# Skip term written by ScalarE as the first addend of the state sum, product with the gate on GpSimd

## The chip, the cores and the metric

The kernel runs on one core of a Trainium2 chip. The metric is the device time of one execution in microseconds (us). Before the change it is 14584.36 us, the median of three runs (14581.27 to 14587.92).

## What is computed

The reference is a network of four residual stages on 32 images of 56x56 pixels and 64 channels: a 3x3 convolution, a mixture of 8 experts, a Mamba block that scans each image column, and a second mixture of experts. The change lies in the Mamba block. Cut to its core:

```python
xc = silu(conv(x W_in_x));  z = x W_in_z
dt = softplus(...);  dA = exp(dt * A[:, s]);  dBu = dt * xc * B[s]      # for each of 16 states s
h_s[t] = dA * h_s[t-1] + dBu                                             # scan over the 56 pixels of a column
y = sum_s h_s * C[s]                                                     # the state sum
y = y + xc * D_skip                                                      # the skip term
y = y * silu(z)                                                          # the gate
out = rms_norm(y W_out) + residual
```

## The kernel before

All 32 images run through a software pipeline of three stages: F (convolution and first experts of the next image), M (scan of this image) and B (output of the Mamba block and second experts of the image before). A pass of the steady loop handles one image in M and takes some 450 us. It is cut into 128 ticks, and a schedule written out by hand (`ticks()`, L63) says which job each engine runs in which tick; every engine takes its jobs strictly in that order and waits on semaphores.

M splits an image into 8 chunks of 448 or 336 columns (`CHUNKS`); each has 16 states, so tick t belongs to chunk k = t // 16 and state s = t % 16. In tick t VectorE (DVE) makes the product of the state before with its C row (`product`, L1131, into one of four `state` buffers), forms dBu (L1143) and runs the scan (L1146). The C row comes as `rows_b`, a broadcast DMA that SyncE (SP) issues (`rows_in`, L556) in a queue it shares with the loads of the experts' masks (`mask_in`, L584); a mask load waits until GpSimd has weighed an earlier expert unit (`weighed`). TensorE broadcasts the B row (L1344) in the same queue as the experts' products.

GpSimd (POOL) adds the products into `ysum` (`accumulate`, L688, two buffers for alternate chunks). State 0 has no instruction of its own: the one for state 1 adds the two state buffers. In the same queue GpSimd weighs the experts' hidden layers (L696), runs large layer-norm steps on 112x1792 elements (L626 among others) and forms dt (L656 to L673).

Two ticks after a chunk's end (`post_gate`, tick 16(k+1)+2; for the last chunk tick 2 of the next pass) VectorE adds the skip term (L1156) and multiplies by the gate (L1159) in place; the semaphore `y_done` tells that the chunk's sum is finished. TensorE's `post_out` (L1363) reads it eight ticks later, for the last chunk in the same tick, and ScalarE's `pre_in` (L835) of the chunk after next waits for it one tick later, since it overwrites `xc` and `zg`. ScalarE (ACT) prepares the next chunk's `xc`, `zg`, `dt` and the decays dA (L889, from tick 14 of the chunk before); these wait for GpSimd's `dt_done` (L669, tick 12).

Other lines named below: L1022 adds the convolution's result to x, L1092 an expert sum to x, L1045 the router's logits (all DVE, from TensorE's banks); L1323 is the z part of `pre_in` on TensorE, L1307 the transposes ahead of L1092, L742 (ACT) the squares and L968 (DVE) the sums of a layer norm.

Of the kernel before, what the change touches and what calls it, by code (L numbers as in the profile page):

```python
# [62 lines left out]
def ticks():  # L63
# [20 lines left out]
    for k in range(NCH):  # L84
# [11 lines left out]
        put(p + 12, st, "pre_dt", k)  # L96

# [169 lines left out]
def build(nc, x, conv_w, conv_b, gate_w, gate_b, W1, b1, W2, b2, W_in, dconv_w, dconv_b, W_xproj, W_dt, b_dt,  # L267
          A_log, D_skip, W_out, ln_w, router_w, w1, bb1, w2, bb2, out):
    with ExitStack() as ctx:
# [123 lines left out]
        for n in ("x_exp", "z_exp", "x_log", "z_log", "x_sig", "z_sig", "xc_done", "z_done", "bc_hi", "bc_rest", "bc_mid", "bc_done",  # L393
                  "dt_abs", "dt_relu", "dt_exp", "dt_done",
                  "dtx_done", "y_skip", "y_done", "out_copied", "r_squared", "r_summed"):
# [5 lines left out]
        sem("acc_done", NCH * (S - 1))  # L401
# [192 lines left out]
        def _(pool):  # L594
# [80 lines left out]
            def accumulate(a, t):  # L675

                k, s = divmod(t, S)
                if s == 0:
                    return
                n = cols(k)[-1]  # L680
                pool.wait_ge(*nth("g_done", a, t + 1))
                if s == 1:
                    pool.wait_ge(*nth("out_copied", a, k - 1))
                    before = state[:, (t - 1) % NST, :n]
                else:
                    pool.wait_ge(*nth("acc_done", a, k * (S - 1) + s - 1))
                    before = ysum[:, k % 2, :n]
                TT(ysum[:, k % 2, :n], before, state[:, t % NST, :n], ALU.add).then_inc(sems["acc_done"], 1)  # L688
# [8 lines left out]

            def core(body, a, k, s):
# [3 lines left out]
            def core_tail(body, a):  # L702
# [3 lines left out]
                         expert_weigh=expert_weigh, core=core, core_tail=core_tail)  # L706
# [4 lines left out]
        def _(act):  # L711
# [170 lines left out]

            def decay(body, a, k, s):
# [8 lines left out]
            def post_out(body, a, k):  # L892
                wh, j0, n, _ = cols(k)
                bank = shared(body, "post_out", k)
                if k == 0:
# [10 lines left out]
                         pre_log=pre_log, pre_mid=pre_mid, decay=decay, post_out=post_out)  # L906
# [9 lines left out]
        def _(dve):  # L916
# [203 lines left out]
            def product(a, t):  # L1120
# [3 lines left out]
                if old >= 0:  # L1124
                    dve.wait_ge(*nth("acc_done", a, old // S * (S - 1) + max(old % S, 1)))
                else:
                    dve.wait_ge(*nth("acc_done", a, old % S - (S - 1)))
# [24 lines left out]
            def post_gate(body, a, k):  # L1152

                n, b = cols(k)[-1], k % 2
                dve.wait_ge(*nth("acc_done", a, (k + 1) * (S - 1)))
                dve.scalar_tensor_tensor(out=ysum[:, b, :n], in0=xc[:, b, :n], scalar=dskip[:, :], in1=ysum[:, b, :n],  # L1156
                                         op0=ALU.mult, op1=ALU.add).then_inc(sems["y_skip"], 1)
                dve.wait_ge(*nth("y_skip", a, k + 1))
                dve.tensor_tensor(ysum[:, b, :n], ysum[:, b, :n], zg[:, b, :n], ALU.mult).then_inc(sems["y_done"], 1)  # L1159

# [244 lines left out]
```

## Time and profile before

| | before |
|---|---|
| median of three runs | 14584.36 us |
| the profiled execution | 14578.06 us, span 14576.1 us |
| busy: DVE / POOL / PE / ACT | 77% / 67% / 59% / 56% |
| mean granted TensorE clock | 0.696 |
| post_gate on DVE, L1156 and L1159, 256 each | 449.6 + 174.9 us |
| accumulate on POOL, L688, 3584 + 256 | 3651.3 + 261.1 us |

The page gives busy time by engine over the span, which averages over ticks with different limits; the timeline of a stretch gives for each instruction its start, its duration and, in brackets, the idle time of its engine just ahead of it with what ended it. The duration of an instruction includes time in which it is held up after its start: L1156 takes between 0.54 and 4.76 us. All timelines below are of one steady pass, from 6998 to 7441 us, in which post_gate runs at 7004.67, 7068.35, 7132.56, 7190.67, 7238.40, 7286.78, 7343.50 and 7391.86 us.

### The profile page before, as it was taken

The page shows a single profiled execution, that of the slowest core. Times are in us where ns is not written, and L with a number is a line of the kernel's source. Part 1 is how long each engine was busy: PE and PEld are TensorE (multiplying, and loading weights), DVE is VectorE, ACT ScalarE, POOL GpSimd, SP SyncE. Part 2 cuts the span into 40 slices and gives each one's busy share as a digit, 9 for nine tenths or more (in the row PEclk, how much of TensorE's full clock was granted, in tenths as well). Part 3 has the DMA queues.
Part 4 walks back from the last instruction along what each step waited for, and adds up shares of the span by engine and source line. Part 5 has one row for each costly group of instructions (what it writes and reads, how often), then busy time and mean ns, then how long its engine had stood idle before and what let it go on. Part 6 is the DMA issues. An engine that isn't in the chain of part 4 may idle for free.

```text
span 14576.1 us, 164632 instructions
## 1 busy us (share of the span) xinstructions
PE 8576.6 (59%) x29383; PEld 3324.5 (23%) x29383; DVE 11267.6 (77%) x16877; ACT 8148.3 (56%) x15252; POOL 9716.7 (67%) x8859
## 2 busy tenths in 40 slices
PE   4566555665555655566555656555565555655555
PEld 2222222222222222222222222222222222222221
DVE  3877777777787777877777777778777787777886
ACT  3555555555555555555555555555555555655564
POOL 4666667666666666677666766666666667666675
PEclk7666667676766777667666766766676677766766
DMA  3444444544445443444444454444544444443443
GB/s 72 107 119 106 102 104 113 118 109 103 107 103 123 112 107 101 106 120 113 108 104 101 117 120 105 106 106 106 122 109 106 102 107 121 110 108 103 103 122 92
DMA packets 993603, 1575.67 MB, mean 108 GB/s; under 512 B 320400, under 2 KB 723008, under 8 KB 992320
## 3 DMA queue, kind: packets, MB, share of 16 engines
q1 hardware_dynamic: 992320, 1562.62, 43.8%
q14 instruction: 973, 7.97, 0.2%
q8 instruction: 310, 5.08, 0.1%
HBM read 1498.01 MB, written 64.23 MB: 107 GB/s over the span
## 4 chain that ended last, share of the span: by engine, by line
DVE 29%; issue 22%; PE 20%; POOL 10%; ACT 10%; DMA 4%; SPq 2%; DVEq 1%; POOLq 1%; ACTq 0%
DVE pB L1146 8%; PE pH L1280 6%; DVE pB L1143 6%; POOL hid L696 4%; DVE state L1131 4%; PE pY L1297 3%; POOL ysum L688 3%; PE pM L1332 3%; ACT dA L889 2%; ACT hid L815 2%; DMA rows_b<-rows_d 2%; DMA xin<-in_x_dram 2%; POOL lo L656 1%; DVE ysum L1156 1%; PE pB L1344 1%
## 5 line engine op out<-in xcount | busy, mean ns | idle before, releaser
L688 POOL TENSOR_TENSOR ysum<-ysum,state 128x448 f32<-128x448 f32 (+1 forms) x3584 | 3651.3, 1019 | 3310.2 <-DVE state L1131 3301.2
L1146 DVE TENSOR_TENSOR_SCAN pB<-dA,pB 128x448 f32<-128x448 f32 (+1 forms) x4096 | 4009.7, 979 | 433.2 <-DVE pB L1143 14.6
L696 POOL TENSOR_TENSOR hid<-hid,mask 128x448 f32<-128x448 f32 (+1 forms) x3072 | 3123.4, 1025 | 86.7 <-DMA mask<-weights_f_d 39.7
L1344 PE MATMUL pB<-bc,pickm 128*128 128x448 bf16 (+1 forms) x4096 | 1674.7, 421 | 2273.4 <-DVE state L1131 2253.1
L1143 DVE TENSOR_TENSOR pB<-dtx,pB 128x448 f32<-128x448 f32 (+1 forms) x4096 | 2300.6, 562 | 629.7 <-PE pB L1344 478.1
L889 ACT ACTIVATE dA<-dt,A 128x440 f32<-128x440 f32 (+1 forms) x4096 | 2151.8, 603 | 1013.5 <-POOL dt L669 735.3
L1131 DVE TENSOR_TENSOR state<-pB,rows_b 128x448 f32<-128x448 f32 (+1 forms) x4096 | 2309.1, 564 | 473.0 <-DMA rows_b<-rows_d 241.8
L815 ACT ACTIVATE hid<-pH,hbias_f 128x336 f32<-128x336 f32 (+1 forms) x2048 | 1087.3, 582 | 1160.9 <-PE pH L1280 1153.5
L1297 PE MATMUL pY<-hid,wout_f 128*64 128x448 f32 (+1 forms) x4096 | 1189.0, 669 | 867.7 <-POOL hid L696 866.5
L1344 PEld LDWEIGHTS pB<-bc,pickm 128*128 128x128 bf16 x4096 | 428.8, 107 | 4619.5 <-DVE state L1131 3434.3
L1280 PE MATMUL pH<-dual_f,win_f 64*128 64x448 f32 (+1 forms) x4096 | 1245.8, 693 | 392.1 <-ACT hid L815 385.4
L656 POOL TENSOR_TENSOR lo<-lo,fac 128x448 f32<-128x448 f32 (+1 forms) x768 | 786.1, 1024 | 729.0 <-ACT fac L874 728.5
L815 ACT ACTIVATE hid<-pH,hbias_b 128x336 f32<-128x336 f32 (+1 forms) x1024 | 544.9, 583 | 735.5 <-PE pH L1280 732.2
L718 ACT ACT_TABLE_LOAD x719 | 922.5, 1283 | 12.7
L1280 PE MATMUL pH<-dual_b,win_b 64*128 64x336 f32 (+1 forms) x2048 | 722.1, 796 | 214.3 <-ACT hid L815 214.2
L1238 PE MATMUL pY<-cst,cw 128*64 128x336 f32 (+1 forms) x3072 | 688.6, 574 | 218.3 <-ACT square L789 116.0
L1092 DVE TENSOR_TENSOR x<-pM,x 112x512 f32<-112x512 f32 (+1 forms) x256 | 159.7, 624 | 811.1 <-PE pM L1307 811.0
L1297 PE MATMUL pY<-hid,wout_b 128*64 128x336 f32 (+1 forms) x2048 | 612.8, 688 | 113.6 <-POOL hid L696 113.6
L856 ACT ACTIVATE rest<-pM 32x448 f32<-32x448 f32 (+1 forms) x256 | 124.2, 485 | 962.0 <-PE pM L1332 962.0
L688 POOL TENSOR_TENSOR ysum<-state 128x448 f32<-128x448 f32 (+1 forms) x256 | 261.1, 1020 | 515.1 <-DVE state L1131 515.1
L1280 PEld LDWEIGHTS pH<-dual_f,win_f 64*128 64x128 f32 x4096 | 388.1, 232 | 947.7 <-ACT hid L815 711.6
L1332 PE MATMUL pM<-xc,wx 128*128 128x448 f32 (+1 forms) x512 | 404.9, 893 | 329.8 <-DVE xc L1098 329.4
(177 smaller groups left out, 14175.3 us busy)
## 6 DMA issues: line engine op xcount, KB each, us to landing
rows_b<-rows_d SPq DMA_DIRECT2D x1024, 448.0 KB, 5.0
rows_b<-rows_d SPq DMA_DIRECT2D x1024, 336.0 KB, 4.7
mask<-weights_f_d SPq DMA_DIRECT2D x1024, 224.0 KB, 4.6
mask<-weights_f_d SPq DMA_DIRECT2D x1024, 168.0 KB, 4.4
mask<-weights_b_d SPq DMA_DIRECT2D x512, 224.0 KB, 4.4
mask<-weights_b_d SPq DMA_DIRECT2D x512, 168.0 KB, 3.5
xin<-in_x_dram SPq DMA_DIRECT2D x128, 196.0 KB
residual_d<-x SPq DMA_DIRECT2D x32, 784.0 KB, 4.9
```

Source lines behind the costliest of these rows:

```text
L656: TT(lo[:, :n], lo[:, :n], by[:, :n], ALU.mult).then_inc(sems["dt_product"], 1)
L688: TT(ysum[:, k % 2, :n], before, state[:, t % NST, :n], ALU.add).then_inc(sems["acc_done"], 1)
L696: TT(hid[:, slot, :n], hid[:, slot, :n], mask[:, m, wh, :n], ALU.mult).then_inc(sems["weighed"], 1)
L718: act.preload_act_table_set(tables)
L815: go(hid[:, WH * slot + wh, :n], pH[wh][:, :n], ACT.Gelu, bias=hbias[t][:, e:e + 1]).then_inc(sems["gelu_done"], 1)
L889: go(seqs(dA[:, s, :], n)[:, :, 1:H], seqs(dt[:, :], n)[:, :, 1:H], ACT.Exp, scale=A[:, s:s + 1]).then_inc(sems["decay_done"], 1)
L1131: dve.tensor_tensor(state[:, t % NST, :n], pB[t % BBANKS][:, :n], rows_b[:, t // GS % CSLOTS, r:r + n], ALU.mult).then_inc(sems["g_done"], 1)
L1143: dve.tensor_tensor(h, dtx[:, k % 2, :n], h, ALU.mult).then_inc(sems["dBu_done"], 1)
L1146: dve.tensor_tensor_scan(out=h, data0=dA[:, s, :n], data1=h, initial=0.0, op0=ALU.mult, op1=ALU.add).then_inc(sems["scan_done"], 1)
L1280: i = mm(pH[wh][:, :m], win[t][rs, e * 128:(e + 1) * 128], dual[t][rs, c0:c0 + m], start=True, stop=True)
L1297: i = mm(pY[wh * C:wh * C + C, :m], wout[t][:, e, :], hid[:, slot + wh, :m], start=False, stop=False, skip_group_check=True)
L1344: mm(bank[:, :m], pickm[:, s:s + 1].broadcast_to([128, 128]), bc[:, k % 2, :m], start=True, stop=True).then_inc(sems["B_ready"], 1)
```

## The change

ScalarE writes the skip term xc * D_skip into the chunk's `ysum` buffer in tick 12 of the chunk before. GpSimd then adds all 16 states to that buffer, state 0 with an instruction of its own. The product with the gate is GpSimd's too; VectorE has no part in either. A state buffer is free as soon as its own addition is done.

```diff
         put(p + 12, st, "pre_dt", k)
+        put(p + 12, st, "skip", k)
...
-        sem("acc_done", NCH * (S - 1))
+        sem("acc_done", TICKS_N)
...
             def accumulate(a, t):
                 k, s = divmod(t, S)
-                if s == 0:
-                    return
                 n = cols(k)[-1]
                 pool.wait_ge(*nth("g_done", a, t + 1))
-                if s == 1:
-                    pool.wait_ge(*nth("out_copied", a, k - 1))
-                    before = state[:, (t - 1) % NST, :n]
+                if s == 0:
+                    pool.wait_ge(*nth("skip_done", a, k + 1))
                 else:
-                    pool.wait_ge(*nth("acc_done", a, k * (S - 1) + s - 1))
-                    before = ysum[:, k % 2, :n]
-                TT(ysum[:, k % 2, :n], before, state[:, t % NST, :n], ALU.add).then_inc(sems["acc_done"], 1)
+                    pool.wait_ge(*nth("acc_done", a, t))
+                TT(ysum[:, k % 2, :n], ysum[:, k % 2, :n], state[:, t % NST, :n], ALU.add).then_inc(sems["acc_done"], 1)
...
+            def post_gate(body, a, k):                      # now in GpSimd's block
+                n, b = cols(k)[-1], k % 2
+                pool.wait_ge(*nth("acc_done", a, S * (k + 1)))
+                pool.wait_ge(*nth("z_done", a, k + 1))
+                TT(ysum[:, b, :n], ysum[:, b, :n], zg[:, b, :n], ALU.mult).then_inc(sems["y_done"], 1)
...
+            def skip(body, a, k):                           # in ScalarE's block
+                use(LOGS)
+                n, b = cols(k)[-1], k % 2
+                act.wait_ge(*nth("out_copied", a, k - 1))
+                act.wait_ge(*nth("xc_done", a, k + 1))
+                go(ysum[:, b, :n], xc[:, b, :n], ACT.Copy, scale=dskip[:, :]).then_inc(sems["skip_done"], 1)
...
             def product(a, t):                              # DVE
-                if old >= 0:
-                    dve.wait_ge(*nth("acc_done", a, old // S * (S - 1) + max(old % S, 1)))
-                else:
-                    dve.wait_ge(*nth("acc_done", a, old % S - (S - 1)))
+                dve.wait_ge(*nth("acc_done", a, old + 1))
...
-            def post_gate(body, a, k):                      # DVE's, gone
-                n, b = cols(k)[-1], k % 2
-                dve.wait_ge(*nth("acc_done", a, (k + 1) * (S - 1)))
-                dve.scalar_tensor_tensor(out=ysum[:, b, :n], in0=xc[:, b, :n], scalar=dskip[:, :], in1=ysum[:, b, :n],
-                                         op0=ALU.mult, op1=ALU.add).then_inc(sems["y_skip"], 1)
-                dve.wait_ge(*nth("y_skip", a, k + 1))
-                dve.tensor_tensor(ysum[:, b, :n], ysum[:, b, :n], zg[:, b, :n], ALU.mult).then_inc(sems["y_done"], 1)
```

## Rows read from the trace of the kernel before

**Rows 1.** The page, part 1: busy us (share of span) x instructions.

```profile
PE 8576.6 (59%) x29383; PEld 3324.5 (23%) x29383; DVE 11267.6 (77%) x16877; ACT 8148.3 (56%) x15252; POOL 9716.7 (67%) x8859
```

**Rows 2.** Groups by line, DVE: count | busy us, mean ns | idle before, releaser.

```profile
L1156 DVE SCALAR_TENSOR_TENSOR ysum<-xc,dskip,ysum 128x448 f32<-128x448 f32 (+1 forms) x256 | 449.6, 1756 | 1.5 <-POOL ysum L688 1.5
L1159 DVE TENSOR_TENSOR ysum<-ysum,zg 128x448 f32<-128x448 f32 (+1 forms) x256 | 174.9, 683 | 8.8
```

**Rows 3.** Groups by line, POOL.

```profile
L688 POOL TENSOR_TENSOR ysum<-ysum,state 128x448 f32<-128x448 f32 (+1 forms) x3584 | 3651.3, 1019 | 3310.2 <-DVE state L1131 3301.2
```

**Rows 4.** Groups by line, ACT.

```profile
L889 ACT ACTIVATE dA<-dt,A 128x440 f32<-128x440 f32 (+1 forms) x4096 | 2151.8, 603 | 1013.5 <-POOL dt L669 735.3 <-DVE pB L1146 275.9
```

**Rows 5.** Timeline of DVE at 7391 us: start, duration, instruction [idle before].

```profile
7391.86 3.17 DVE L1156 SCALAR_TENSOR_TENSOR ysum<-xc,dskip,ysum 128x336 f32<-128x336 f32 x1
...
7395.49 0.62 DVE L1131 TENSOR_TENSOR state<-pB,rows_b 128x448 f32<-128x448 f32 x1
```

**Rows 6.** Timeline of POOL at 7391 us.

```profile
7390.39 1.13 POOL L688 TENSOR_TENSOR ysum<-state 128x448 f32<-128x448 f32 x1 [12.48 <-DVE state L1131]
7391.48 3.19 POOL L626 TENSOR_TENSOR xh_f<-xin,stat_c 112x1792 f32<-112x1792 f32 x1
```

**Rows 7.** Timeline of PE at 7395 us.

```profile
7395.70 1.62 PE L1363 MATMUL pM<-woutm,ysum 128*112 128x128 f32 x6 [7.32 <-DVE ysum L1159]
```

**Rows 8.** Timeline of DVE from 7004 to 7016 us.

```profile
7004.67 0.66 DVE L1156 SCALAR_TENSOR_TENSOR ysum<-xc,dskip,ysum 128x448 f32<-128x448 f32 x1
...
7005.91 0.68 DVE L1022 TENSOR_TENSOR x<-pM,xin 112x512 f32<-112x512 f32 x1
...
7013.66 1.99 DVE L968 TENSOR_REDUCE stat_b<-square 112x28 f32<-112x1792 f32 x1
```

**Rows 9.** Timeline of PE at 7006 us.

```profile
7006.65 0.83 PE L1323 MATMUL pM<-mst,wz 128*128 128x336 f32 x2 [1.17 <-DVE x L1022]
```

**Rows 10.** Timeline of POOL at 6999 us.

```profile
6998.98 3.19 POOL L626 TENSOR_TENSOR xh_b<-x,stat_b 112x1792 f32<-112x1792 f32 x1
```

**Rows 11.** Timeline of ACT from 7006 to 7010 us.

```profile
7006.10 0.54 ACT L835 ACTIVATE xc<-pM,ndcb 128x336 f32<-128x336 f32 x1 [0.44 <-DVE ysum L1159]
...
7009.35 1.68 ACT L742 ACTIVATE square<-xh_b 112x1792 f32<-112x1792 f32 x1
```

**Rows 12.** Timeline of DVE: the wait that follows post_gate at 7068.35.

```profile
7076.43 0.39 DVE L1045 TENSOR_TENSOR lg<-pM,gbias 112x224 f32<-112x224 f32 x1 [4.96 <-PE pM L1257]
```

**Rows 13.** Timeline of DVE: the waits that follow post_gate at 7190.67 and 7286.78.

```profile
7192.81 0.62 DVE L1131 TENSOR_TENSOR state<-pB,rows_b 128x448 f32<-128x448 f32 x1 [0.55 <-DMA rows_b<-rows_d]
...
7294.04 0.56 DVE L1092 TENSOR_TENSOR x<-pM,x 112x384 f32<-112x384 f32 x1 [4.99 <-PE pM L1307]
```

**Rows 14.** Timeline of DVE at 7132 us.

```profile
7132.56 4.53 DVE L1156 SCALAR_TENSOR_TENSOR ysum<-xc,dskip,ysum 128x336 f32<-128x336 f32 x1
...
7141.51 0.51 DVE L1131 TENSOR_TENSOR state<-pB,rows_b 128x336 f32<-128x336 f32 x1
```

**Rows 15.** Timeline of SP: the DMA of that product's C row.

```profile
7135.06 0.53 SPq L556 DMA_DIRECT2D rows_b<-rows_d  x1
```

**Rows 16.** Tile rows_b, the same DMA: us from issue to landing.

```profile
DMA to landing us min/median/max: 6.0/6.0/6.0
```

**Rows 17.** Timeline of POOL: first addition after post_gate at 7132.56, 7190.67 and 7343.50.

```profile
7138.21 0.90 POOL L688 TENSOR_TENSOR ysum<-ysum,state 128x336 f32<-128x336 f32 x1 [1.49 <-DVE state L1131]
...
7193.59 1.13 POOL L688 TENSOR_TENSOR ysum<-ysum,state 128x448 f32<-128x448 f32 x1 [2.23 <-DVE state L1131]
...
7347.05 0.89 POOL L688 TENSOR_TENSOR ysum<-ysum,state 128x336 f32<-128x336 f32 x1 [1.95 <-DVE state L1131]
```

**Rows 18.** Timeline of DVE from 7343 to 7346 us.

```profile
7343.50 1.97 DVE L1156 SCALAR_TENSOR_TENSOR ysum<-xc,dskip,ysum 128x336 f32<-128x336 f32 x1
...
7345.92 0.55 DVE L1092 TENSOR_TENSOR x<-pM,x 112x384 f32<-112x384 f32 x1
```

**Rows 19.** Timeline of PE at 7344 us.

```profile
7344.28 0.54 PE L1307 MATMUL pM<-ident,ychan 128*112 128x128 f32 x3 [0.45 <-ACT ychan L826]
```

More of the change, by code:

```diff
@@ L394, in build @@
                   "dt_abs", "dt_relu", "dt_exp", "dt_done",
-                  "dtx_done", "y_skip", "y_done", "out_copied", "r_squared", "r_summed"):
+                  "dtx_done", "skip_done", "y_done", "out_copied", "r_squared", "r_summed"):
             sem(n, NCH)
@@ L705, in _ @@
             parts = dict(ln2=ln2, ln5=ln5, rms2=rms2, ln_add=ln_add, mamba_add=mamba_add, pre_log=pre_log, pre_dt=pre_dt,
-                         expert_weigh=expert_weigh, core=core, core_tail=core_tail)
+                         expert_weigh=expert_weigh, post_gate=post_gate, core=core, core_tail=core_tail)
             iterations(pool, lambda body: run_jobs(body, parts))
@@ L905, in _ @@
                          route=route, weights_t=weights_t, expert_in=expert_in, y_copy=y_copy, pre_in=pre_in, pre_silu=pre_silu, pre_proj=pre_proj,
-                         pre_log=pre_log, pre_mid=pre_mid, decay=decay, post_out=post_out)
+                         pre_log=pre_log, pre_mid=pre_mid, decay=decay, skip=skip, post_out=post_out)
             def part(body):
@@ L1150, in core_tail @@
                 product(a, TICKS_N - 1)
-            def post_gate(body, a, k):
-                n, b = cols(k)[-1], k % 2
-                dve.wait_ge(*nth("acc_done", a, (k + 1) * (S - 1)))
-                dve.scalar_tensor_tensor(out=ysum[:, b, :n], in0=xc[:, b, :n], scalar=dskip[:, :], in1=ysum[:, b, :n],
-                                         op0=ALU.mult, op1=ALU.add).then_inc(sems["y_skip"], 1)
-                dve.wait_ge(*nth("y_skip", a, k + 1))
-                dve.tensor_tensor(ysum[:, b, :n], ysum[:, b, :n], zg[:, b, :n], ALU.mult).then_inc(sems["y_done"], 1)
             parts = dict(ln1=ln1, ln4=ln4, rms1=rms1, post_sum=post_sum, cstack=cstack, mstack=mstack, conv_t=conv_t, route=route,
                          y_t=y_t, pre_gate=pre_gate, pre_split=pre_split,
-                         pre_parts=pre_parts, core=core, core_tail=core_tail, post_gate=post_gate)
+                         pre_parts=pre_parts, core=core, core_tail=core_tail)
             iterations(dve, lambda body: run_jobs(body, parts))
```

## Prediction

> **What bounds the kernel now.** I read the page's part 1 first. No engine is full: VectorE is busy 77% of the span, GpSimd 67% [rows 1]. So the sum of busy time does not say what an edit is worth; the order of the queues does. Next the groups by line. post_gate costs VectorE 449.6 + 174.9 = 624.5 us [rows 2], which is 19.5 us of each image's pass of some 450 us. Its first half has a mean of 1756 ns although it is one pass over at most 448 columns. GpSimd's additions are 1.02 us each, and they wait 3301 us in all for VectorE's product [rows 3]: over a whole pass GpSimd follows VectorE. Last I read the timeline at the eight places in a pass where post_gate stands, and asked at each which wait of VectorE comes next. That question decides the case: a gap that VectorE closes is worth something only up to the next thing that it must wait for anyway.
>
> The long cases of L1156 end when GpSimd goes idle. At 7132.56 it takes 4.53 us, to 7137.09 [rows 14], and GpSimd's next addition at 7138.21 comes after 1.49 us of idle [rows 17], so GpSimd's run had ended at 7136.72. At 7391.86 it takes 3.17 us [rows 5], to 7395.03; GpSimd's layer-norm step runs from 7391.48 for 3.19 us [rows 6]. The instruction reads two operands of the SBUF, and it stands until GpSimd stops. The Trainium skill, page SBUF — State Buffer, section "SBUF: two separate sides", says that such a VectorE instruction and a GpSimd instruction exclude each other for the length of one instruction. By that rule the hold at 7132.56 would be about one GpSimd instruction; the row there shows a whole run of them. The sum below is the same by either, since it goes by what comes after the hold.
>
> **VectorE's part, place by place.** Places are named by the start of L1156.
>
> 7391.86 (last chunk, tick 2). VectorE's product comes at 7395.49 [rows 5]; without post_gate it could start at 7391.86, 3.6 us earlier. But here TensorE, ScalarE and the layer norm hang on y_done: L1363 starts at 7395.70 after waiting 7.32 us for it [rows 7]. In the new order GpSimd's addition of 7390.39 ends at 7391.52 [rows 6], the product with the gate follows, ahead of the layer-norm step, for 1.02 us [rows 3], and L1363 can start at about 7392.6. That is 3.1 us earlier, the smaller of the two numbers, and I take it: 3.1. The layer-norm step is pushed back by 1.02 us; its reader on ScalarE is queued behind ScalarE's work on this chunk, which itself moves 3.1 us forward.
>
> 7004.67 (tick 18). Nothing holds L1156 here. The next instruction, L1022, starts at 7005.91 [rows 8], 1.24 us later, and TensorE's L1323 waits for that one [rows 9], so TensorE moves too: 1.24.
>
> 7068.35 (tick 34). VectorE then idles 4.96 us until the router's logits [rows 12], which depend on work of TensorE and ScalarE that was started before: 0.
>
> 7132.56 (tick 50). Two ticks on, the product at 7141.51 [rows 14] needs C rows that SP issues at 7135.06 [rows 15] and that land 6.0 us later [rows 16], at 7141.06. SP's queue there is held by mask loads that wait for GpSimd's weighing, and the unit that it waits for is weighed ahead of both new instructions. So of some 5 us only 7141.51 - 7141.06 = 0.45 are to be had.
>
> 7190.67 and 7238.40 (ticks 66, 82). After post_gate VectorE already waits for C rows, 0.55 us in the first of these two alike [rows 13]: 0.
>
> 7286.78 (tick 98). VectorE waits 4.99 us for an expert sum [rows 13]: 0.
>
> 7343.50 (tick 114). L1092 runs at 7345.92 [rows 18]; its transposes end at 7344.28 + 0.54 = 7344.82 [rows 19]: 1.10.
>
> Together 3.1 + 1.24 + 0.45 + 1.10 = 5.9 us per image of the 19.5.
>
> **GpSimd's part.** It gets two more instructions per chunk, an addition for state 0 and the product with the gate: 16 x 1.02 = 16.3 us per image [rows 3]. At five places (7132.56 to 7343.50) it is in a run without idle, so the two make the run 2.0 us longer. The cover is the idle after the run: 1.49, 2.23 and 1.95 us at three of them [rows 17], time in which GpSimd waits for a VectorE that post_gate holds. Where VectorE's next product is fixed by a DMA or by TensorE, that idle stays and takes up the two; at 7132.56 some 0.5 us stick out. The bounds for all five are 0 and 5 x 2.04 = 10.2 us per image; I take 0, since the idles are the nearest rows. Behind the new instructions are queued the weighings, and behind these TensorE's expert products and SP's mask loads and C rows; that is the way by which the 10.2 would reach the path.
>
> The addition for state 0 also brings a wait: GpSimd now stands until VectorE has made the product of a chunk's first state. Queued behind it at tick 17 is the layer-norm step that now starts at 6998.98 [rows 10]. It will start after the product of the tick ahead, some 2.8 us later, and y_done of this place comes some 1.2 us later too, since that step now lies ahead of it; L835, which now follows y_done at 7006.10, moves by that. ScalarE then reaches the squares at 7009.35 + 1.2, ends them by 7012.2 [rows 11], and their reader on VectorE stands at 7013.66 [rows 8] - 1.24 = 7012.4. Covered, by little; without that cover it costs up to 1 us per image, which is in the range.
>
> **ScalarE's part.** The skip term is not in the trace. The nearest row is the decay, an activation with a scale by partition, 603 ns [rows 4]; with this 8 x 0.6 = 4.8 us per image. It is queued ahead of the decays, which wait 735 us in all for GpSimd's dt [rows 4], 2.9 us per chunk, so I take 0; uncovered it would be 4.8. Its own waits, for xc and for the buffer's last reader, are on work done ticks earlier. It needs the table that the decay two ticks on would load, so a table load moves and none is added. The freed state buffer and the dropped y_skip are worth nothing that I can see.
>
> **The sum.** 32 images x 5.9 = 188 us. The profiled execution took 14578 us, 6 less than the median of the runs, a difference that I leave out: 14578 - 188 = 14390 us.
>
> **Rivals.** *GpSimd becomes the bound.* At the five places the two instructions push the weighings, TensorE's queue and the C rows back by their whole length, and the gains there (0.45, 1.10) fall away: 10.2 - 3.1 - 1.24 = 5.9 us lost per image, 14578 + 188 = 14766 us. It decides from where the two exceed the idle after the run. For it: the runs without idle there, and 0.5 us already missing at 7132.56. Against it: the idles of rows 17. The Trainium skill, page GPSIMD Engine Reference, section "Engine selection", speaks for this rival: it puts elementwise work on VectorE, as GpSimd is about twice as slow with two inputs. The rows agree on the size, 1.02 against 0.68 us with holds; they also show that VectorE is held while GpSimd runs, which the choice by speed alone leaves out.
>
> *The gain is swallowed.* The 3.1 and the 1.24 us run into a later fixed point of the pass, as those at ticks 34 and 98 do: 14578 us, no change. Against it: after both places the next waits are on TensorE and ScalarE work that y_done or VectorE itself starts.
>
> *All holds pay.* If the C rows and the expert chain move forward as well, half of the 19.5 us come back: 14578 - 32 x 9.8 = 14264 us. Against it: mask loads pace SP, and they wait for GpSimd, which has more to do.
>
> **How the numbers follow.** Forecast 14390 us, chance 0.62, by itself 14330 to 14480 (up to the case that only the 3.1 holds: 14578 - 99). Larger gain 0.10, no change 0.12, slower 0.16. The range 14290 to 14590 holds the forecast, the case of no change and half of the larger gain, 0.79; it leaves out the slower case. A measurement here tells some 0.2% (29 us) from no change: faster 0.72, same 0.12, slower 0.16.
>
> **What would show it.** Right: at tick 2 TensorE's post_out starts some 3 us sooner after the scan ahead of it; VectorE's waits at ticks 35 and 98 grow by the time of post_gate; at ticks 66 and 82 its wait for C rows grows to 2 us or more; GpSimd's idle after the five runs goes to near 0; ScalarE's wait for dt shrinks by the skip's 0.6. Wrong: VectorE or SP waiting longer than that for GpSimd or TensorE between ticks 48 and 120, or a new wait on the layer norm after tick 18.

## The result and the profile after

The changed kernel takes 14347.9 us (median of four runs, 14341.41 to 14360.31) against 14582.82 us for the kernel before on the same chip: a ratio of 0.9838 with a 95% interval of [0.9822, 0.9853]. That is 235 us, or 7.3 us per image, against a forecast of 188 us and 5.9. The profiled execution took 14360.31 us, span 14358.5.

The busy times, from part 1 of the page of the kernel after (compare [rows 1]):

```profile
PE 8528.6 (59%) x29383; PEld 3296.2 (23%) x29383; DVE 10654.1 (74%) x16365; ACT 8295.5 (58%) x15508; POOL 10190.7 (71%) x9371
```

VectorE does 613 us less, and only 218 us of that are in the time of the profiled execution (14578.06 - 14360.31). The groups by line of the kernel after show the two new instructions, the state sum, VectorE's product with the C rows, ScalarE's decays, and VectorE's addition of the expert sum:

```profile
L700 POOL TENSOR_TENSOR ysum<-ysum,zg 128x448 f32<-128x448 f32 (+1 forms) x256 | 259.8, 1015 | 0.1
L893 ACT ACTIVATE ysum<-xc,dskip 128x448 f32<-128x448 f32 (+1 forms) x256 | 158.0, 617 | 2.7
L685 POOL TENSOR_TENSOR ysum<-ysum,state 128x448 f32<-128x448 f32 (+1 forms) x4096 | 4170.4, 1018 | 3139.8 <-DVE state L1140 3112.8 <-ACT stat_r L754 2.6
L1140 DVE TENSOR_TENSOR state<-pB,rows_b 128x448 f32<-128x448 f32 (+1 forms) x4096 | 2307.0, 563 | 777.4 <-DMA rows_b<-rows_d 506.0 <-DVE pB L1155 53.8 <-POOL ysum L685 13.8
L901 ACT ACTIVATE dA<-dt,A 128x440 f32<-128x440 f32 (+1 forms) x4096 | 2151.9, 604 | 873.2 <-POOL dt L670 627.3 <-DVE pB L1155 243.6
L1104 DVE TENSOR_TENSOR x<-pM,x 112x512 f32<-112x512 f32 (+1 forms) x256 | 159.8, 624 | 912.0 <-PE pM L1307 911.6
```

The same view of the kernel before, for the last two of VectorE's lines:

```profile
L1131 DVE TENSOR_TENSOR state<-pB,rows_b 128x448 f32<-128x448 f32 (+1 forms) x4096 | 2309.1, 564 | 473.0 <-DMA rows_b<-rows_d 241.8 <-DVE pB L1146 14.9 <-POOL ysum L688 5.5
L1092 DVE TENSOR_TENSOR x<-pM,x 112x512 f32<-112x512 f32 (+1 forms) x256 | 159.7, 624 | 811.1 <-PE pM L1307 811.0
```

This is where most of the rest went. Of the 624.5 us that post_gate held VectorE [rows 2], 264 came back as waits for C rows (241.8 to 506.0) and 101 as waits for expert sums (811.0 to 911.6).

To see where in a pass the time left, I took from the traces the time from one scan of VectorE to the next (L1146 before, L1155 after), as the mean of 28 steady passes, and added it up over stretches of ticks (each tick rounded to 0.01 us). The last columns belong to experiments below; "rows" is the move of the C rows' loads.

```
us per image        before  after  change  skip alone  gate alone  after+rows  before+rows
ticks   0 to  17     71.42  67.90   -3.52       70.29       69.29       67.90        71.46
ticks  18 to  33     63.97  63.08   -0.89       63.22       63.41       63.17        64.03
ticks  34 to  47     56.63  55.41   -1.22       56.55       56.57       55.27        56.81
ticks  48 to  65     63.82  62.56   -1.26       64.18       62.47       60.11        63.67
ticks  66 to  81     49.87  50.52   +0.65       49.30       50.12       47.09        48.25
ticks  82 to  97     48.82  48.92   +0.10       48.84       48.76       48.77        49.01
ticks  98 to 113     55.95  55.89   -0.06       55.71       56.02       56.07        55.60
ticks 114 to 127     39.17  38.17   -1.00       39.09       38.23       37.76        39.32
sum                 449.65 442.45   -7.20      447.18      444.87      436.14       448.15
```

Not all of the differences in this table come from the order of work. In these traces TensorE's clock is granted at two levels, full (2.4 GHz) and half (1.2 GHz), and a stretch in which VectorE waits for TensorE is longer where more of it falls to the lower one. Tick 42, where VectorE waits for TensorE's L1307, shows it in two passes of the kernel after; a row gives the window, its length, the busy time and the instructions of PE, PEld, DVE, ACT and POOL, the granted clock and the DMA's load:

```profile
5668.76:5678.05 9.29, 6.41 (x31) 2.54 (x29) 2.89 (x5) 6.33 (x14) 3.08 (x4) 0.98 0.65 148
8761.35:8772.49 11.14, 9.03 (x31) 3.66 (x29) 2.89 (x5) 6.55 (x14) 3.09 (x4) 0.68 0.70 170
```

TensorE's 31 matmuls take 6.41 us in one and 9.03 in the other. From pass to pass of one kernel, over the 12 traces, 0.01 less of granted clock goes with 0.33 us more in ticks 48 to 65, 0.29 in ticks 66 to 81 and 0.26 in ticks 114 to 127 (correlations of -0.93, -0.84 and -0.81). The mean clocks before and after are 0.720 and 0.748, 0.733 and 0.710, and 0.700 and 0.717 there. So, as an estimate from these slopes, some 0.9 of the 1.26 us gained in the first stretch, all of the 0.65 us lost in the second and nearly half of the 1.00 us in the third go with the clock; of the whole pass it is some 0.9 of 7.2 us, and nothing in ticks 0 to 33. Why the changed kernel is granted another clock at these ticks stays open.

At tick 2 (last chunk) the timeline of the kernel after, pass of 7266 to 7710 us, reads:

```profile
7274.33 1.13 POOL L685 TENSOR_TENSOR ysum<-ysum,state 128x448 f32<-128x448 f32 x1 [1.23 <-DVE state L1140]
...
7274.89 1.10 DVE L1155 TENSOR_TENSOR_SCAN pB<-dA,pB 128x448 f32<-128x448 f32 x1
7275.42 0.89 POOL L700 TENSOR_TENSOR ysum<-ysum,zg 128x336 f32<-128x336 f32 x1
7276.08 0.62 DVE L1140 TENSOR_TENSOR state<-pB,rows_b 128x448 f32<-128x448 f32 x1
7276.27 3.19 POOL L627 TENSOR_TENSOR xh_f<-xin,stat_c 112x1792 f32<-112x1792 f32 x1
...
7276.44 1.61 PE L1363 MATMUL pM<-woutm,ysum 128*112 128x128 f32 x6 [4.03 <-POOL ysum L700]
```

and the scan that corresponds, in the timeline of the kernel before:

```profile
7390.86 1.10 DVE L1146 TENSOR_TENSOR_SCAN pB<-dA,pB 128x448 f32<-128x448 f32 x1
```

TensorE's post_out starts 1.55 us after the scan's start, against 7395.70 - 7390.86 = 4.84 [rows 7]: 3.3 us sooner. At tick 18 (scan at 7333.79), in the same pass:

```profile
7331.87 3.19 POOL L627 TENSOR_TENSOR xh_b<-x,stat_b 112x1792 f32<-112x1792 f32 x1
...
7334.80 0.68 DVE L1034 TENSOR_TENSOR x<-pM,xin 112x512 f32<-112x512 f32 x1
...
7336.12 1.14 POOL L700 TENSOR_TENSOR ysum<-ysum,zg 128x448 f32<-128x448 f32 x1
...
7337.37 0.54 ACT L839 ACTIVATE xc<-pM,ndcb 128x336 f32<-128x336 f32 x1 [1.69 <-POOL ysum L700]
...
7339.63 1.69 ACT L746 ACTIVATE square<-xh_b 112x1792 f32<-112x1792 f32 x1
...
7342.54 1.99 DVE L980 TENSOR_REDUCE stat_b<-square 112x28 f32<-112x1792 f32 x1
```

VectorE goes on 1.24 us sooner (L1034 right behind the scan; before, post_gate lay between [rows 8]). The layer-norm step on GpSimd comes later, and so does `y_done`, but VectorE's reader of the squares stands without a wait. The six other places, from ticks 35, 50, 52, 66, 82, 98 and 114 of the same pass; in brackets is the wait that follows the gap:

```profile
7405.14 0.39 DVE L1057 TENSOR_TENSOR lg<-pM,gbias 112x224 f32<-112x224 f32 x1 [5.66 <-PE pM L1257]
...
7462.96 0.51 DVE L1140 TENSOR_TENSOR state<-pB,rows_b 128x336 f32<-128x336 f32 x1 [1.77 <-DMA rows_b<-rows_d]
...
7468.99 0.51 DVE L1140 TENSOR_TENSOR state<-pB,rows_b 128x336 f32<-128x336 f32 x1 [2.15 <-DMA rows_b<-rows_d]
...
7521.19 0.62 DVE L1140 TENSOR_TENSOR state<-pB,rows_b 128x448 f32<-128x448 f32 x1 [4.03 <-DMA rows_b<-rows_d]
...
7521.89 1.13 POOL L685 TENSOR_TENSOR ysum<-ysum,state 128x448 f32<-128x448 f32 x1 [0.93 <-DVE state L1140]
...
7570.48 0.62 DVE L1140 TENSOR_TENSOR state<-pB,rows_b 128x448 f32<-128x448 f32 x1 [2.63 <-DMA rows_b<-rows_d]
...
7623.16 0.56 DVE L1104 TENSOR_TENSOR x<-pM,x 112x384 f32<-112x384 f32 x1 [5.66 <-PE pM L1307]
...
7624.22 0.90 POOL L685 TENSOR_TENSOR ysum<-ysum,state 128x336 f32<-128x336 f32 x1 [3.76 <-DVE state L1140]
...
7673.91 0.56 DVE L1104 TENSOR_TENSOR x<-pM,x 112x384 f32<-112x384 f32 x1 [1.17 <-PE pM L1307]
```

At each of them VectorE now waits where post_gate stood: for C rows at ticks 50 to 82, where the product of tick 66 waited 0.55 us before [rows 13], and for TensorE at ticks 35, 98 and 114.

### The profile page after: what moved, and what is told of

The parts are those of the page before. It is cut to its first block, busy times and chain, and to the rows that moved or that the text cites. A ratio compares the mean times of both kernels' runs of the same rounds, so it can differ in the third digit from the quotient of the medians.

```text
span 14358.5 us, 162495 instructions
## 1 busy us (share of the span) xinstructions
PE 8528.6 (59%) x29383; PEld 3296.2 (23%) x29383; DVE 10654.1 (74%) x16365; ACT 8295.5 (58%) x15508; POOL 10190.7 (71%) x9371
## 4 chain that ended last, share of the span: by engine, by line
issue 36%; DVE 19%; POOL 19%; PE 13%; ACT 6%; DMA 3%; SPq 1%; POOLq 1%; DVEq 1%; ACTq 0%
POOL ysum L685 8%; POOL hid L693 7%; DVE pB L1155 5%; PE pH L1280 4%; DVE pB L1152 4%; DVE state L1140 3%; ACT hid L819 2%; DMA xin<-in_x_dram 2%; PE pY L1297 2%; PE pM L1332 1%; DMA rows_b<-rows_d 1%; POOL lo L657 1%; ACT dA L901 1%; PE pM L1213 1%; PE pM L1257 1%
## 5 line engine op out<-in xcount | busy, mean ns | idle before, releaser
L685 POOL TENSOR_TENSOR ysum<-ysum,state 128x448 f32<-128x448 f32 (+1 forms) x4096 | 4170.4, 1018 | 3139.8 <-DVE state L1140 3112.8
L1155 DVE TENSOR_TENSOR_SCAN pB<-dA,pB 128x448 f32<-128x448 f32 (+1 forms) x4096 | 4008.5, 979 | 442.3 <-DVE pB L1152 14.6
L1140 DVE TENSOR_TENSOR state<-pB,rows_b 128x448 f32<-128x448 f32 (+1 forms) x4096 | 2307.0, 563 | 777.4 <-DMA rows_b<-rows_d 506.0
L901 ACT ACTIVATE dA<-dt,A 128x440 f32<-128x440 f32 (+1 forms) x4096 | 2151.9, 604 | 873.2 <-POOL dt L670 627.3
L1104 DVE TENSOR_TENSOR x<-pM,x 112x512 f32<-112x512 f32 (+1 forms) x256 | 159.8, 624 | 912.0 <-PE pM L1307 911.6
L1297 PEld LDWEIGHTS pY<-hid,wout_f 128*64 128x64 f32 x4096 | 245.5, 164 | 1462.4 <-POOL hid L693 1231.6
```

The source lines that it names most:

```text
L685: TT(ysum[:, k % 2, :n], ysum[:, k % 2, :n], state[:, t % NST, :n], ALU.add).then_inc(sems["acc_done"], 1)
L901: go(seqs(dA[:, s, :], n)[:, :, 1:H], seqs(dt[:, :], n)[:, :, 1:H], ACT.Exp, scale=A[:, s:s + 1]).then_inc(sems["decay_done"], 1)
L1140: dve.tensor_tensor(state[:, t % NST, :n], pB[t % BBANKS][:, :n], rows_b[:, t // GS % CSLOTS, r:r + n], ALU.mult).then_inc(sems["g_done"], 1)
L1155: dve.tensor_tensor_scan(out=h, data0=dA[:, s, :n], data1=h, initial=0.0, op0=ALU.mult, op1=ALU.add).then_inc(sems["scan_done"], 1)
L1297: i = mm(pY[wh * C:wh * C + C, :m], wout[t][:, e, :], hid[:, slot + wh, :m], start=False, stop=False, skip_group_check=True)
```

## The experiments

My theory ("the order") was that post_gate's time counts only where the next thing that VectorE or TensorE waits for moves with it: at ticks 2, 18 and 114, and little at 50. The main rivals were that each microsecond taken from VectorE counts in proportion ("the share"), that GpSimd becomes the bound, and that the gain is swallowed.

**The skip term alone.** The product with the gate goes back to VectorE:

```diff
-                pool.wait_ge(*nth("acc_done", a, S * (k + 1)))
-                pool.wait_ge(*nth("z_done", a, k + 1))
-                TT(ysum[:, b, :n], ysum[:, b, :n], zg[:, b, :n], ALU.mult).then_inc(sems["y_done"], 1)
+                dve.wait_ge(*nth("acc_done", a, S * (k + 1)))
+                dve.tensor_tensor(ysum[:, b, :n], ysum[:, b, :n], zg[:, b, :n], ALU.mult).then_inc(sems["y_done"], 1)
```

> Half of the change: ScalarE writes the skip term and GpSimd adds all 16 states, but the product with the gate stays on VectorE at its old place. Order theory (the gain is the time by which y_done or VectorE's next instruction moves before the next wait that is fixed otherwise): the product is itself an instruction with two SBUF operands, so GpSimd's run now holds it as it held the skip instruction. At tick 2 it ends with the layer-norm step as before (gain 0.1 us), at tick 18 one of two unheld instructions is gone (0.6), at ticks 50 and 114 nothing. 0.7 us x 32 = 22 us: 14560 us, 14530 to 14600. Share theory (each part pays by its share of VectorE's 624 us): 0.72 of the 235 us, 14413 us.

Measured: 14503.4 us, 0.9948 [0.9935, 0.9962] of the kernel before, 79 us or 2.5 us per image. Neither number was met; it lies between the two. The group of VectorE's remaining instruction, and its longest kind of case in the timeline, beside GpSimd:

```profile
L1165 DVE TENSOR_TENSOR ysum<-ysum,zg 128x448 f32<-128x448 f32 (+1 forms) x256 | 549.3, 2146 | 1.5 <-POOL ysum L685 1.5
```

```profile
7554.16 5.02 DVE L1165 TENSOR_TENSOR ysum<-ysum,zg 128x336 f32<-128x336 f32 x1
...
7555.72 1.14 POOL L693 TENSOR_TENSOR hid<-hid,mask 128x448 f32<-128x448 f32 x1
...
7556.81 0.92 POOL L685 TENSOR_TENSOR ysum<-ysum,state 128x336 f32<-128x336 f32 x1
...
7557.66 1.15 POOL L693 TENSOR_TENSOR hid<-hid,mask 128x448 f32<-128x448 f32 x1
...
7559.68 0.90 POOL L685 TENSOR_TENSOR ysum<-ysum,state 128x336 f32<-128x336 f32 x1 [0.86 <-DVE state L1140]
```

The hold was not removed; it went to whichever instruction of post_gate was left, whose mean rose from 683 ns [rows 2] to 2146, and it again ends when GpSimd's run ends (7558.81, against 7559.18). VectorE's part of post_gate fell by only 624.5 - 549.3 = 75 us. At the whole change's rate, 235 us for 624.5, that would be worth 28 us, so with this smaller saving the share fails as well, on the other side. The next run does not tell the two theories apart: it takes 361 us off VectorE (624.5 - 263.6), 136 us by that rate, and gains 142. What speaks against the share are the runs further below that leave VectorE's work as it is, or add to it at two kinds of places. The order's price was too low at tick 2: I had put 0.1 us there, and tick 2 became 0.64 us shorter, about the first instruction's own length; at tick 18 the 0.6 us that I had put came (0.57). The table has -1.13 and -0.75 us in these two stretches, most of the 2.5.

**The product with the gate alone.** The skip term stays on VectorE, and GpSimd's product waits for it:

```diff
-                dve.wait_ge(*nth("y_skip", a, k + 1))
-                dve.tensor_tensor(ysum[:, b, :n], ysum[:, b, :n], zg[:, b, :n], ALU.mult).then_inc(sems["y_done"], 1)
+                pool.wait_ge(*nth("y_skip", a, k + 1))
+                pool.wait_ge(*nth("z_done", a, k + 1))
+                TT(ysum[:, b, :n], ysum[:, b, :n], zg[:, b, :n], ALU.mult).then_inc(sems["y_done"], 1)
```

> The other half: VectorE still adds the skip term, GpSimd multiplies by the gate after it; the state sum is as before. Order theory: GpSimd now stops for VectorE's skip instruction, which therefore is held no longer than the addition ahead of it. At tick 2 it ends at about 0.7 us after the scan and y_done comes some 2.1 us sooner, at tick 18 0.6, at tick 50 up to 0.45, at tick 114 1.0: 4.1 us x 32 = 131 us: 14450 us, 14420 to 14520. Share theory: 0.28 of the 235 us, 14517 us. If the holds alone counted and GpSimd's stop cost as much, 14583 us.

Measured: 14440.59 us, 0.9908 [0.9893, 0.9923], 142 us, as the order has it. The table's sums of the two halves, -2.5 and -4.8 us per image, add up to the whole change's -7.2. The groups:

```profile
L1163 DVE SCALAR_TENSOR_TENSOR ysum<-xc,dskip,ysum 128x448 f32<-128x448 f32 (+1 forms) x256 | 263.6, 1030 | 1.5 <-POOL ysum L688 1.5
...
L703 POOL TENSOR_TENSOR ysum<-ysum,zg 128x448 f32<-128x448 f32 (+1 forms) x256 | 259.8, 1015 | 185.4 <-DVE ysum L1163 185.4
```

The skip term's instruction is the same as before and takes 1030 ns instead of 1756 [rows 2], since GpSimd's next instruction is now one that waits for it: GpSimd stands idle (185.4 us) and holds nobody.

**Work put back on VectorE, at places said to be worth nothing.** On the changed kernel, a sum over 1024 columns (1.19 us in the trace) into a tile that nobody reads, at ticks 34, 66, 82 and 98:

```diff
+        if k in (1, 3, 4, 5):
+            put(p + 2, st, "pad", k)
...
+                dve.tensor_reduce(padout[:, 0:1], win["f"][:, 0:1024], X, ALU.add).then_inc(sems["padded"], 1)
```

> The changed kernel with one more VectorE instruction (a sum over 1024 columns of a constant, some 1.2 us, one SBUF operand) where post_gate stood at ticks 34, 66, 82 and 98, the places that the prediction put at nothing. Order theory: the waits behind them shrink by as much, 14348 us, up to 14360. If each microsecond of VectorE counts: 4 x 1.2 x 32 = 154 us more, 14500 us.

**The same work at places said to be worth all.** Ticks 2 and 18:

```diff
+        if k in (0, 7):
+            put(p + 2, st, "pad", k)
```

> The same extra instruction at ticks 2 and 18, the two places that the prediction priced highest. Order theory: at tick 18 the whole 1.2 us, at tick 2 0.9 to 1.2 us (VectorE there waits a little for y_done's followers): 2.1 to 2.4 us x 32 = 67 to 77 us more, 14415 to 14425 us. If the gain of these places is swallowed by a later wait: 14348 us.

Measured: 14398.21 us for the four places (0.9878 [0.9862, 0.9893]) and 14420.92 us for the two (0.9891 [0.9875, 0.9906]). The two places cost 73 us, 2.3 of the 2.4 us put in per image, as expected, but not all of it arose there. Tick 18 grew by 1.11 us. Tick 2 grew by 0.92, of which ticks 3 and 4 gave back 0.54; and 0.92 came in ticks 34 to 47, where nothing was put in. So tick 18 lies on the path with all of its work and tick 2 with a part; the agreement of the sum is partly luck.

The four cost 50 us, 1.6 of 4.8, where I expected 12 us at most. Tick by tick, ticks 66, 82 and 98 took the work in by their waits (-0.06, -0.06 and -0.16 us against the changed kernel). The stretch 34 to 47 grew by 1.06, but in the other padded kernel, which has no pad there, it grew by 0.92 as well (55.41 to 56.47 and 56.33). So tick 34's pad cost about 0.1 us by this comparison. Of both growths 0.58 and 0.73 us are tick 42's, where the granted clock was 0.724 in both padded kernels and 0.834 in the changed one. With the four places a further 1.0 us came in ticks 98 to 127, where the clock was 0.698 and 0.697 against 0.710 and 0.717. The four places are worth little, as I had said; my number for the whole run was wrong, since the clock and the stops of the last section, which move with a change of VectorE's instruction stream, had no term in it.

**More work on GpSimd.** One addition more right behind the product with the gate at ticks 50, 66, 82, 98 and 114:

```diff
+        if k in (2, 3, 4, 5, 6):
+            put(p + 2, st, "pad", k)
...
+                TT(padout[:, :WIDE], win["f"][:, 0:WIDE], win["f"][:, WIDE:2 * WIDE], ALU.add).then_inc(sems["padded"], 1)
```

> Built on the changed kernel: one more GpSimd addition of 448 columns (into a tile that nobody reads) right behind the product with the gate at the five places where GpSimd is in a run without idle (ticks 50, 66, 82, 98, 114), so 5 us more GpSimd work per image there. Theory that GpSimd keeps some slack at these places because VectorE waits there for C rows or for TensorE (in the profile after it waits 1.6, 3.4, 3.0, 6.4 and 1.7 us at these ticks): 14350 to 14400 us, no more than a third of the added work. Rival, GpSimd has become the bound between ticks 50 and 120: all of it counts, 5 x 1.02 x 32 = 163 us, 14511 us.

Measured: 14346.76 us, 0.9837 [0.9822, 0.9852], the changed kernel's time. Its timeline at tick 66 shows why 1.14 us more on GpSimd cost nothing:

```profile
7509.70 0.91 POOL L704 TENSOR_TENSOR ysum<-ysum,zg 128x336 f32<-128x336 f32 x1
7510.55 1.14 POOL L710 TENSOR_TENSOR padout<-win_f 128x448 f32<-128x448 f32 x1
...
7511.40 0.62 DVE L1150 TENSOR_TENSOR state<-pB,rows_b 128x448 f32<-128x448 f32 x1 [3.29 <-DMA rows_b<-rows_d]
...
7511.64 1.14 POOL L697 TENSOR_TENSOR hid<-hid,mask 128x448 f32<-128x448 f32 x1
```

The product and the pad run while VectorE waits for its C row, which sets when GpSimd's next addition can start. GpSimd is not the bound here; it has the 5 us per image to spare.

**The order at tick 2.** The last chunk's product with the gate stands behind the layer-norm step in GpSimd's queue:

```diff
-        put(p + 2, st, "post_gate", k)
+        if k < NCH - 1:
+            put(p + 2, st, "post_gate", k)
...
     norm("c", "F", 0, 2, 4, 6, 8)
+    put(2, "B", "post_gate", NCH - 1)
```

> Built on the changed kernel: for the last chunk alone the product with the gate stands behind the layer-norm step in GpSimd's queue at tick 2 instead of ahead of it. Theory that the gain at tick 2 is the earlier y_done (TensorE's output projection and all behind it wait for it): y_done comes later by the layer-norm step, 3.2 us per image, 14348 + 102 = 14450 us. Rival, the gain at tick 2 is only VectorE's freed time, and the layer norm's own chain counts as much as y_done: 14348 us or a little less.

Measured: 14448.31 us, 0.9909 [0.9894, 0.9924], 100 us more than the changed kernel. Its timeline:

```profile
7328.72 3.19 POOL L629 TENSOR_TENSOR xh_f<-xin,stat_c 112x1792 f32<-112x1792 f32 x1
7331.87 0.90 POOL L702 TENSOR_TENSOR ysum<-ysum,zg 128x336 f32<-128x336 f32 x1
...
7332.89 1.62 PE L1365 MATMUL pM<-woutm,ysum 128*112 128x128 f32 x6 [7.18 <-POOL ysum L702]
...
7335.01 0.35 DVE L997 TENSOR_REDUCE stat_r<-rsq 112x3 f32<-112x192 f32 x1 [3.27 <-ACT rsq L915]
```

post_gate is off VectorE here as well, and nearly the whole gain of tick 2 is gone: VectorE now waits 3.27 us for what follows TensorE's post_out, and ticks 0 to 17 take 70.97 us, against 67.90 in the changed kernel and 71.42 before. It was `y_done`, not VectorE's time, that the change brought forward there.

**C rows sooner.** On the changed kernel, each load of C rows two ticks sooner in SP's queue:

```diff
-        tick = GS * (g - 1)
-        put(tick % TICKS_N, "M" if g else "F", "rows_in", g)
+        tick = GS * (g - 1) - 2
+        put(tick % TICKS_N, "M" if tick >= 0 else "F", "rows_in", g)
```

> Built on the changed kernel: SP issues each load of C rows two ticks sooner in its queue, ahead of one or two mask loads (the same loads, the same buffers). In the profile after, VectorE waits for C rows at ticks 48, 50, 52, 64, 66 and 82 for 3.2 + 1.6 + 2.5 + 0.9 + 3.4 + 3.0 = 14.6 us per image. Theory that the place of these loads in SP's queue is what swallowed the gain of the chunks at ticks 50, 66 and 82: 3 to 9 us per image come back, 14060 to 14250 us. Rival, GpSimd's weighings pace this stretch and the rows only wait beside them: within 14320 to 14380 us, the wait for rows replaced by one for GpSimd or TensorE. Third case, the mask loads now stand behind the rows and come late: slower than 14380 us.

Measured: 14300.02 us, 0.9811 [0.9798, 0.9825], only 48 us less than the changed kernel, between the cases that I had named. From tick 1 to 126 it gained 5.5 us per image and at tick 127 another 1.2, and it lost 5.1 at tick 0, whose first scan is at 7239.56 in the timeline:

```profile
7236.10 0.36 SPq L557 DMA_DIRECT2D rows_b<-rows_d  x1
...
7239.00 2.67 SPq L517 DMA_DIRECT2D xin<-in_x_dram  x4
...
7247.67 2.02 DVE L972 TENSOR_REDUCE stat_c<-xin 112x28 f32<-112x1792 f32 x1 [7.01 <-DMA xin<-in_x_dram]
```

The load of the next image's x now stands behind a load of C rows that goes out only 3.5 us ahead of that scan (by the code it waits for a row buffer that one of the pass's last ticks frees). So the move was kept for the middle only, on both kernels:

```diff
-        tick = GS * (g - 1)
+        tick = GS * (g - 1) - (2 if 20 <= g <= 42 else 0)
```

> Built on the changed kernel: the loads of C rows stand two ticks sooner in SP's queue only where the rows are for ticks 40 to 85; the others keep their place. In the run with all of them sooner, the ticks 1 to 126 lost 5.5 us per image against the changed kernel, and tick 0 gained 5.2, where VectorE's first layer-norm sum then waited 7.0 instead of 1.9 us for the load of x that stood behind those rows. Theory that these two are separate: 14348 - 32 x 5.5 = 14172 us (14140 to 14220). Rival, what comes sooner in the middle of the pass is taken back at its end by a fixed chain (the load of x, the store): near the run with all of them sooner, 14300 us.

> The same move of the C rows' loads, alone, on the kernel before. There VectorE waits for C rows for 7.5 us per image (3.1 of them at tick 48, 1.0 and 0.8 at ticks 66 and 82), against 14.6 in the changed kernel. Theory that the C rows swallowed the change's gain at ticks 50, 66 and 82: here the move is worth only 2 to 3 us per image, 14480 to 14515 us, and the change together with it is worth 300 us or more instead of 235. Rival, the two have nothing to do with each other: the move is worth the same 176 us here, 14400 us.

Measured: 14159.91 us on the changed kernel (0.9712 [0.9698, 0.9726] of the kernel before) and 14534.82 us on the kernel before (0.9966 [0.9953, 0.9978] of 14580.31 us, measured beside it). The first is as expected; the second misses the 14480 to 14515 us that I had put. The move is worth 188 us with the change and 45 without; the change is worth 235 us without the move and 14534.82 - 14159.91 = 375 with it. VectorE's product with the C rows, in the groups of the first and of the second of the two:

```profile
L1140 DVE TENSOR_TENSOR state<-pB,rows_b 128x448 f32<-128x448 f32 (+1 forms) x4096 | 2307.5, 563 | 300.7 <-DVE pB L1155 62.4 <-DMA rows_b<-rows_d 13.8 <-POOL ysum L685 6.0
```

```profile
L1131 DVE TENSOR_TENSOR state<-pB,rows_b 128x448 f32<-128x448 f32 (+1 forms) x4096 | 2305.5, 563 | 248.9 <-DVE pB L1146 22.7 <-POOL ysum L688 5.6 <-DMA rows_b<-rows_d 5.0
```

The wait for rows is gone from both (13.8 and 5.0 us). In the table, the change with the rows out of the way gains 63.67 - 60.11 = 3.6 us in ticks 48 to 65 and 48.25 - 47.09 = 1.2 us in ticks 66 to 81, where alone it gained 1.3 and lost 0.65. These two stretches hold 4.1 of the 4.8 us per image by which the change is worth more. At equal clock, by the slopes given with the table, it is some 3.5 of 4.2 us. So the C rows had swallowed that part: the runs show it. Change and move together are the fastest version of this study, 420 us under the kernel before.

**Places in the instruction stream.** 64 waits that are already fulfilled, in VectorE's queue at tick 0 of the changed kernel:

```diff
+                if t == 0:
+                    for _ in range(64):
+                        dve.wait_ge(sems["loaded"], loads[0])
```

> Built on the changed kernel: 64 waits that are already fulfilled put into VectorE's queue at tick 0, so that every later instruction of the image's pass stands 64 places further on. In the profile after, VectorE stands for 0.36 us more than usual ahead of its instructions 192, 320, 448, 576 and 832 of the pass, 128 or 256 apart, in every pass (ticks 23, 33, 45, 65, 103). Theory that these stops go by the place in the instruction stream: they leave these ticks and come 64 instructions sooner or hide in waits that are there anyway; 14348 plus at most 64 x 0.03 x 32 = 60 us of the waits themselves, minus up to 32 x 1.8 = 58 us, so 14290 to 14410 us, and the stops are gone from ticks 23, 33, 45, 65 and 103. Rival, they belong to those instructions themselves (a buffer, a port, an engine): they stay at these ticks with 0.36 us.

Measured: 14635.62 us, 1.0042 [1.0027, 1.0058], far from my bound. The waits stand right behind the loop's branch. VectorE's idle there, in the changed kernel and in this one, and the waits' own records in the same window of this one:

```profile
7709.69 0.63 DVE L1152 TENSOR_TENSOR pB<-dtx,pB 128x448 f32<-128x448 f32 x1 [4.79 <-issue]
```

```profile
7863.76 0.63 DVE L1155 TENSOR_TENSOR pB<-dtx,pB 128x448 f32<-128x448 f32 x1 [15.73 <-issue]
```

```profile
L1148 DVEq EVENT_SEMAPHORE  x32: 21/50/50, 7852.8 to 7863.5; - x32
```

That is 10.9 us more, but not evenly spread over the waits. The trace has 32 of the 64 on record, 0.098 us from one to the next, with one stop of 7.7 us behind the third; in 27 of the 28 steady passes this stop is between 5.1 and 8.4 us long. So most of the price is a stop near the branch and not the waits, for which I had put 0.03 us each without a row. What the stop waits for, and whether the 32 waits without a record lie in it, no run shows. What the run was for it did show; that is in the last section.

## Why the prediction came out as it did

The mechanism held: the time was decided at the places, one by one, and not by VectorE's share. The sum came out 1.3 us per image short (5.9 against 7.2 in the table), and its terms missed in both directions. It has no term for TensorE's granted clock, and by the estimate given with the table some 0.9 of the 1.3 us are the clock's; at equal clock the gain would be some 6.3.

*Tick 2, 3.1 us.* Ticks 0 to 17 gave 3.52, and tick 2 alone 3.44. post_out starts 3.3 us sooner. I had taken the smaller of two numbers, `y_done`'s, and the run with the product behind the layer norm shows that this was the right one to take; VectorE's own time has some slack there, as the pad at tick 2 showed. Pushing the layer-norm step back cost nothing visible.

*Tick 18, 1.24 us.* Tick 18 is shorter by exactly 1.24. The wait of the state-0 addition that I priced is there: the layer-norm step starts 1.92 us ahead of the scan instead of 4.68 (7003.66 - 6998.98, [rows 10]), 2.8 us later, as worked out. L839 follows the scan by 3.58 us, where it was 2.44 [rows 11], 1.1 us later. But the squares end only 0.2 us later in relation to the scan, not 1.2, since the z part of pre_in, which used to come late (L837 waited 0.87 us in the trace of before), no longer does. So the cover that I called little is 1.2 us wide.

*Tick 34, 0.* The wait for logits grew, if by less than post_gate's time (5.66 against 4.96 [rows 12]), and yet the stretch 34 to 47 gave 1.22. That is the step of the sum that missed by most, and not because of post_gate. Ticks 33 to 35 together, which hold the stop of tick 33 (last section), post_gate and the wait, gave 0.1. Half of the 1.22, 0.61 us, is tick 42's, and there it is the clock: a granted clock of 0.735 before and 0.834 after, at 0.06 us for each 0.01 of clock from pass to pass of either kernel, makes 0.6 us. Another 0.35 is the stop of tick 33: it is counted in the stretch before, and the wait of tick 35 takes it in here, as the 0.1 us of the three ticks together shows. The five kernels with the changed kernel's VectorE stream (the changed one, the padded GpSimd, the product behind the layer norm, the two with C rows sooner) have 0.78 to 0.83 at tick 42 and take 55.3 to 55.6 us in the stretch; all others have 0.68 to 0.75 and take 56.3 to 56.8. So post_gate is worth next to nothing at this place, as predicted. Why the clock at tick 42 goes with the VectorE stream stays open.

*Tick 50, 0.45 us.* Ticks 50 and 52 together gave 2.69 - 1.86 = 0.83, of a stretch whose gain is mostly the clock's. The cause was right: the C rows take the rest. The size came from one pass.

*Ticks 66 and 82, 0.* The waits for C rows grew to 4.03 and 2.63 us, as foreseen (2 or more). The stretch 66 to 81 became 0.65 us longer, which is what its lower clock makes by the estimate; at equal clock the 0 held.

*Tick 98, 0.* It held: the stretch moved by 0.06, and the wait for the expert sum took post_gate's time (5.66 against 4.99 us [rows 13]).

*Tick 114, 1.10 us.* The stretch gave 1.00, but tick 114 itself only 0.69; 0.47 came at tick 122, where VectorE also waits for TensorE's L1307. That the size agrees is in part luck.

*GpSimd, 0 of 10.2 us.* It held, with room: 5 us more per image cost nothing. The idles of [rows 17] were the right rows to go by; after tick 66 0.93 us of 2.23 is left, and after tick 98 there are 3.76, so the sign that this idle goes to near 0 failed there. The Trainium skill, page GPSIMD Engine Reference, section "Engine selection", would have left the product on VectorE. The runs decide otherwise for this place: 1015 ns on GpSimd replaced an instruction that has 683 ns behind one that takes the hold and 2146 ns when it must take the hold itself.

*The hold.* The Trainium skill, page SBUF — State Buffer, section "SBUF: two separate sides", has the exclusion last one instruction. The trace differs: the 5.02 us of the run with the skip term alone span several GpSimd instructions of 0.9 to 1.15 us and end with the last of their run, as the longer reading from [rows 14] had it.

*ScalarE, 0.* The skip takes 617 ns against the 603 used, and the decays' wait for dt fell from 735.3 [rows 4] to 627.3 us, 0.42 us per chunk of the 0.62: most of it is covered in that wait.

*Rivals.* "GpSimd becomes the bound" fell with the padded GpSimd. "The gain is swallowed" is what happened at ticks 50 to 98, but not at ticks 2, 18 and 114. "All holds pay" named the right condition: with the C rows sooner, 12 us per image come back instead of 7.

## What to carry to other kernels

Price work taken off an engine place by place, by the next thing that is waited for, and write down which queue sets that thing: here the C rows in SP's queue took back more than the change brought, and moving 23 DMA issues two ticks sooner made the same change worth 375 us instead of 235. An instruction that is held by another engine passes its hold on to its neighbour when only a part of the group is moved, so look at which instruction would stand there next. Before a change of half a microsecond in a stretch is put down to the order of work, compare the granted clock of the two stretches: at tick 42 it made 9.3 or 11.1 us of the same work, and at ticks 66 to 81 it explains a loss that looked like one of the change.

## What the runs showed of the hardware

VectorE's changed stream brought new stops. In the kernel after, the product of tick 33 has an idle that its counterpart before does not have, and that no other engine and no DMA ends (VectorE's own scan is named):

```profile
7395.60 0.51 DVE L1140 TENSOR_TENSOR state<-pB,rows_b 128x336 f32<-128x336 f32 x1 [0.44 <-DVE pB L1155]
```

It is there in all 28 steady passes, and likewise at ticks 23, 45, 65 and 102: 0.36 us more than the usual gap each, 1.8 us per image. Counted in the trace, these are VectorE's instructions 192, 320, 448, 576 and 832 of a pass, 128 or 256 apart; in the run with the skip term alone there are two such stops, at 433 and 689, and in the one with four pads two, at 568 and 824, again 256 apart. The kernel before has one, ahead of the scan of tick 53. With the 64 waits put in, the product of tick 33 stands without it:

```profile
7538.36 0.51 DVE L1140 TENSOR_TENSOR state<-pB,rows_b 128x336 f32<-128x336 f32 x1
```

Ticks 23, 33, 45 and 102 became 0.36, 0.35, 0.36 and 0.35 us shorter there, and so did ticks 23, 33 and 45 in both runs with pads on VectorE. So the stops belong to a place in the instruction stream and not to the instructions that show them, and an edit of VectorE's queue moves them; only at tick 65 the time did not change. The traces also have packets that the page counts as instruction loads (its queue q14). Behind the instruction that the stop of tick 33 delays one starts after 0.68 us in the median and 1.03 at most, in all of 27 passes, where a moment picked at random has one within 1.1 us in 7% of cases. So loads run at some of these places; behind those of ticks 23 and 65 they come later (medians of 2.6 and 1.8 us), and that they cause the stops no run shows. Their cost is not simply 0.36 us each: where a wait follows, it takes them in.
